# Attention block with gated FFN: batch 0's maxima ride in the query stack, batch 1's stack loads ahead of rows and weights, and the first step and the tail are reordered

**Profile.** The page is one execution under the profiler, slowest core; times in us unless marked ns, Lnnn a source line. Parts: engine busy times, 40 slices in busy tenths (PEclk is TensorE's granted clock), DMA queues, the critical chain, the costliest instruction groups (busy, mean ns, idle before and its releaser), DMA issues.

```text
span 228.5 us, 4989 instructions
## 1 busy us (share of the span) xinstructions
PE 188.7 (83%) x1841; PEld 115.7 (51%) x1849; DVE 161.3 (71%) x488; ACT 137.4 (60%) x240; POOL 73.3 (32%) x87
## 2 busy tenths in 40 slices
PE   8899885898997989888999999899979987761404
PEld 8555454345653456446656665665545564441202
DVE  2763571574989468987996889599789968249481
ACT  2336652451484298749777977887795588582340
POOL 6051647033149201860173128015511301301210
PEclk9999996758999599999999999999999999795575
DMA  5656999840114320451145225204500000000000
GB/s 171 215 146 176 295 232 354 202 130 19 52 55 125 87 66 3 134 134 41 45 133 136 83 56 150 63 21 128 137 20 3 4 6 17 0 10 8 0 18 18
DMA packets 19267, 21.11 MB, mean 92 GB/s; under 512 B 2388, under 2 KB 17172, under 8 KB 18988
## 3 DMA queue, kind: packets, MB, share of 16 engines
q1 hardware_dynamic: 18786, 20.60, 32.4%
q10 hardware_dynamic: 458, 0.20, 0.3%
HBM read 7.84 MB, written 0.82 MB: 38 GB/s over the span
## 4 chain that ended last, share of the span: by engine, by line
PE 53%; DVE 22%; issue 9%; DMA 5%; SPq 4%; ACT 4%; POOL 1%; POOLq 0%; DVEq 0%; ACTq 0%
PE ps_m L1288 8%; PE ps_o L1415 8%; PE ps_m L1312 8%; PE ps_s L1336 6%; PE ps_t L1393 6%; DVE mx L908 6%; DVE hb L1040 3%; PE ps_m L1300 3%; PE ps_m L1476 3%; PE ps_m L1440 2%; DMA w_sb<-wT 2%; DMA stk_q<-parts 2%; SPq L417 2%; PE ps_m L1459 2%; DVE yo L1048 1%
## 5 line engine op out<-in xcount | busy, mean ns | idle before, releaser
L683 ACT ACTIVATE pr<-ps_t 128x400 f32<-128x400 f32 (+1 forms) x96 | 47.5, 502 | 36.0 <-PE ps_t L1393 35.6
L908 DVE TENSOR_REDUCE mx<-ps_s 100x1 f32<-100x361 f32 x112 | 54.3, 525 | 4.4 <-PE ps_s L1336 3.1
L1415 PE MATMUL ps_o<-pr,va 128*32 128x100 f32 (+1 forms) x768 | 36.8, 270 | 3.0 <-ACT pr L683 2.9
L1336 PE MATMUL ps_s<-stk_k,stk_q 96*128 96x361 bf16 x112 | 33.0, 343 | 6.0 <-DVE mx L908 3.0
L1393 PE MATMUL ps_t<-stk_q,stk_k 98*128 98x100 bf16 (+1 forms) x384 | 33.4, 214 | 0.0
L1415 PEld LDWEIGHTS ps_o<-pr,va 128*32 128x32 f32 (+1 forms) x768 | 15.7, 111 | 28.9 <-issue 22.8
L1393 PEld LDWEIGHTS ps_t<-stk_q,stk_k 98*128 98x128 bf16 (+1 forms) x384 | 22.1, 100 | 13.4 <-issue 7.6
L1288 PE MATMUL ps_m<-ctx_sb,w_sb 128*128 128x361 f32 x64 | 24.9, 518 | 0.3 <-DMA ctx_sb<-ctxT 0.3
L1312 PE MATMUL ps_m<-w_sb,ctx_sb 128*128 128x256 f32 (+1 forms) x88 | 25.1, 413 | 0.0
L554 POOL TENSOR_TENSOR xb<-x,b2g 100x256 f32<-100x256 f32 x8 | 5.8, 728 | 55.3 <-DVE mvf L998 55.3
L633 ACT ACTIVATE kqf<-ps_m,col_sb 128x361 f32<-128x361 f32 x16 | 9.0, 564 | 18.0 <-PE ps_m L1288 18.0
(11 more groups left out here) (189 smaller groups left out, 324.9 us busy)
## 6 DMA issues: line engine op xcount, KB each, us to landing
stk_k<-parts SPq DMA_DIRECT2D x42, 180.5 KB, 2.8
stk_q<-parts SPq DMA_DIRECT2D x46, 64.0 KB, 2.4
ctx_sb<-ctxT SPq DMA_DIRECT2D x8, 361.0 KB, 3.7
stk_k<-parts SPq DMA_DIRECT2D x12, 90.2 KB, 2.2
w_sb<-wT SPq DMA_DIRECT2D x4, 256.0 KB, 5.1
w_sb<-w1T SPq DMA_DIRECT2D x1, 1024.0 KB, 9.7
w_sb<-w2T SPq DMA_DIRECT2D x1, 1024.0 KB, 7.2
out<-yo SPq DMA_DIRECT2D x8, 100.0 KB
```

Of the source, the lines that this page charges most:

```text
L683: nc.scalar.activation(pr[0:KEYS[c], u % 3, :], ps_t[0:KEYS[c], u % 2, 0:G * LQ], ACT.Exp, scale=SCALE).then_inc(exp_done, 1)
L908: V.reduce_max(mx[:, s:s + 1], ps_s[0:LQ, s % 3, 0:LK], AX_X).then_inc(s_read, 1)
L1336: MM(ps_s[:, s % 3, 0:LK], stk_q[0:TR, b % RING, s, :], stk_k[0:TR, b % RING, s, :], start=True, stop=True).then_inc(s_full, 1)
L1415: last = MM(ps_o[32 * j:32 * j + 32, g * LQ:(g + 1) * LQ], va[0:KEYS[c], b % 2, c, s, :], pr[0:KEYS[c], u % 3, j * LQ:(j + 1) * LQ], start ...
```

**Old kernel.**

- time, median of 3 runs: 238.75 us (231.78 to 240.81)
- profiled execution, its own time: 231.83 us
- its span: 228.5 us
- mean granted TensorE clock: 0.907
- TensorE matmul, busy: 188.7 us (83%)
- VectorE, busy: 161.3 us (71%)
- ScalarE, busy: 137.4 us (60%)
- GpSimd, busy: 73.3 us (32%)

**Reference program.**

```python
def act_quant(x):
    scale = 127.0 / jnp.clip(jnp.max(jnp.abs(x), axis=-1, keepdims=True), 1e-05)
    return jnp.clip(jnp.round(x * scale), -128.0, 127.0) / scale
def weight_quant(w):
    scale = 1.0 / jnp.clip(jnp.mean(jnp.abs(w)), 1e-05)
    return jnp.clip(jnp.round(w * scale), -1.0, 1.0) / scale
def bitlinear(x, w, b):                      # rmsnorm, both quantizations, product
    return jnp.einsum('bsd,fd->bsf', act_quant(rmsnorm(x)), weight_quant(w)) + b
def xattn(query, value):                     # q, k, v are split into 16 heads
    q, k, v = query @ wq.T + bq, value @ wk.T + bk, value @ wv.T + bv
    attn = softmax(einsum('bhqd,bhkd->bhqk', q, k) / 4, axis=-1)
    return einsum('bhqk,bhkd->bhqd', attn, v).reshape(b, -1, 256) @ dense.T + bd
x = x + tanh(g_xattn) * xattn(layernorm(x), ctx)           # x 8 x 100 x 256, ctx 8 x 361 x 256
n = layernorm(x)
x = x + tanh(g_ffn) * bitlinear(gelu(bitlinear(n, w1, b1)), w2, b2)   # 256 -> 1024 -> 256
```

**Patch.** Batch 0's negated maxima are transposed to partitions 96 and 97 (with zeros in 96 columns ahead of them) and written by ScalarE straight into the query stack's two spare rows, so batch 0's scores are one matmul of 98 rows like the others and the matmul of line 1390 is gone. Batch 1's keys and queries are split separately, and the row constants, W1 and W2 are issued after its stack. In step 0, units of work change place on TensorE and ScalarE. The product with the gate behind W2's scale moves to the end of step 1. In the tail, batch 7's residual and factor come before batch 6's, GpSimd's rounding of batch 7 moves to VectorE, batch 5's result leaves from a bank of `ps_s`, the last split is 3 to 5 instead of half to half, and matmuls whose result is not used (`fill`) are added. The semaphores `k0_*` are renamed `key_*`; the order of the two rotating PSUM banks follows the new order of work.

```diff
-        nm0 = sb("nm0", [LQ, NH, MR], BF16)
-        nm0T = sb("nm0T", [MR, NH // G, G * LQ], BF16)
+        nm0 = sb("nm0", [LQ, NH, TR + MR], BF16)
...
-        FIRST_BY = [4, 6, 8, 8, 10, 12, 14, 16]
+        FIRST_BY = [6, 8, 8, 8, 10, 12, 14, 16]
...
+        SPLIT = [(0, 3), (3, FCH)]
+        FILL = (8, 4, 6)
...
-                sp.dma_start(row_sb[:, D:R1], rows[D:R1].partition_broadcast(P)).then_inc(s_row, 16)
-                sp.dma_start(w1_sb[:, :, :], w1T).then_inc(s_w1, 16)
...
             def stack(b, part):
 
-                sp.wait_ge((p0_done, p1_done, p2_done)[part], b + 1)
+                if b == 1:
+                    sp.wait_ge((key_part, key_part1, key_part2)[part], 3)
+                else:
+                    sp.wait_ge((p0_done, p1_done, p2_done)[part], b + 1)
...
+                    sp.dma_start(row_sb[:, D:R1], rows[D:R1].partition_broadcast(P)).then_inc(s_row, 16)
+                    sp.dma_start(w1_sb[:, :, :], w1T).then_inc(s_w1, 16)
                     sp.dma_start(w_sb[:, 3], wT[:, 3]).then_inc(s_wd, 16)
-                    sp.dma_start(w2_sb[:, :, :], w2T).then_inc(s_w2, 16)
-                    sp.dma_start(row_sb[:, R1:R1 + F], rows[R1:R1 + F].partition_broadcast(P)).then_inc(s_b1, 16)
                 if st.maxs and b >= 0:
                     maxima(b + 1, st)
+                if b == 0:
+                    sp.dma_start(row_sb[:, R1:R1 + F], rows[R1:R1 + F].partition_broadcast(P)).then_inc(s_b1, 16)
+                    sp.dma_start(w2_sb[:, :, :], w2T).then_inc(s_w2, 16)
...
+            def second_split(st):
+                q = slice(CH * LK, CH * KQ)
+                k = slice(0, CH * LK)
+                gp.wait_ge(key_part2, 2)
+                gp.wait_ge(key_part, 3)
+                nc.gpsimd.tensor_tensor(res[:, k], kqf[:, 1, k], parts[:, 0, k], ALU.subtract).then_inc(key_res, 1)
+                gp.wait_ge(first_stacked, FIRST_STACKS)
+                gp.wait_ge(free[st.bank("Q")], st.before("Q") + 1)
+                nc.gpsimd.tensor_copy(parts[:, 0, q], kqf[:, 1, q]).then_inc(p0_done, 1)
+                gp.wait_ge(p0_done, 2)
+                nc.gpsimd.tensor_tensor(res[:, q], kqf[:, 1, q], parts[:, 0, q], ALU.subtract).then_inc(r1_done, 1)
+                gp.wait_ge(key_part1, 3)
+                nc.gpsimd.tensor_tensor(parts[:, 2, k], res[:, k], parts[:, 1, k], ALU.subtract).then_inc(key_part2, 1)
+                gp.wait_ge(p1_done, 2)
+                nc.gpsimd.tensor_tensor(parts[:, 2, q], res[:, q], parts[:, 1, q], ALU.subtract).then_inc(p2_done, 1)
...
-                    residue(1, 1)
-                    residue(1, 2)
+                    second_split(st)
                     x_roots()
-                    gate_biases()
-                    x_bias(0)
...
+                    gate_biases()
+                    x_bias(0)
...
+            def second_keys_part0(st):
+                k = slice(0, CH * LK)
+                act.wait_ge(free[st.bank("K0")], st.before("K0") + 1)
+                act.wait_ge(free[st.bank("K1")], st.before("K1") + 1)
+                act.wait_ge(first_stacked, FIRST_STACKS)
+                act.wait_ge(late_part0, LATE_PART0)
+                nc.scalar.activation(parts[:, 0, k], kqf[:, 1, k], ACT.Copy).then_inc(key_part, 1)
+            def second_keys_part1():
+                k = slice(0, CH * LK)
+                act.wait_ge(key_res, 3)
+                wait_stacks(act, 0)
+                nc.scalar.activation(parts[:, 1, k], res[:, k], ACT.Copy).then_inc(key_part1, 1)
+            def second_queries_part1():
+                q = slice(CH * LK, CH * KQ)
+                act.wait_ge(r1_done, 2)
+                nc.scalar.activation(parts[:, 1, q], res[:, q], ACT.Copy).then_inc(p1_done, 1)
...
-                nc.scalar.activation(nm0T[:, g, :], ps[0:MR, 0:G * LQ], ACT.Copy).then_inc(free[st.bank(f"m{g}")], 1)
+                first = FIRST[g * G]
+                nc.scalar.activation(stk_q[TR:TR + MR, 0, first:first + 2 * G - 1:2, 0:LQ],
+                                     ps[TR:TR + MR, 0:G * LQ].rearrange("r (h q) -> r h q", q=LQ), ACT.Copy
+                                     ).then_inc(free[st.bank(f"m{g}")], 1)
...
+                        second_keys_part0(step_before(st))
                     if b == 0 and u == 3:
-                        part1(1)
+                        second_keys_part1()
                     if b == 0 and u == 4:
+                        second_queries_part1()
+                    if b == 0 and u == 5:
                         k_evict(2, st, "K0")
-                    if b == 0 and u == 4:
+                    if b == 0 and u == 8:
                         act.wait_ge(s_row, 16)
                         nc.scalar.activation(tg[:, :], gates, ACT.Tanh).then_inc(tanh_done, 1)
-                    if b == 0 and u in (8, 10):
-                        magnitudes(0, u // 10)
+                    if b == 0 and u in (10, 11):
+                        magnitudes(0, u - 10)
...
+                V.memset(nm0[:, :, :], 0.0).then_inc(nm0_zeroed, 1)
...
+                values(1, STEPS[2], "V01")
...
-                    link(V.tensor_tensor(wdeq[:, o], wmean[:, o], tg[:, 1:2], ALU.mult))
...
+                if b == 1:
+                    link(V.tensor_tensor(wdeq[:, 1:2], wmean[:, 1:2], tg[:, 1:2], ALU.mult))
...
+            def five_result():
+                dv.wait_ge(five_full, 1)
+                dv.wait_ge(out_done[1], 16 * 2)
+                V.scalar_tensor_tensor(out=yo[:, 1], in0=ps_s[0:LQ, 1, 0:D], scalar=dq[:, 1:2], in1=xb2[:, 1],
+                                       op0=ALU.mult, op1=ALU.add).then_inc(y_ready, 1)
             def tail(st):
                 b = st.n
 
-                dv.wait_ge(sq_done, b)
-                v6 = fct[:, 0, 7:8]
-                link(V.tensor_scalar(v6, ss[:, :], 1.0 / F, EPS, ALU.mult, ALU.add))
-                factor(0, v6, big[:, 1:2], 1.0, six_factor)
                 residual(b, st)
-
-                link(V.bn_stats(bstf[:, :], x1[:, b % 2]), lambda: step_size(0, 1))
+                link(V.bn_stats(bstf[:, :], x1[:, b % 2]))
                 V.bn_aggr(mvf[:, :], bstf[:, :]).then_inc(mean_ready, 1)
                 dv.wait_ge(mean_ready, b + 1)
                 v7 = fct[:, 1, 7:8]
                 link(V.tensor_scalar(v7, mvf[:, 1:2], 1.0 + EPS, EPS * EPS, ALU.mult, ALU.add), lambda: centre(b))
                 place = [0]
 
-                def between():
+                def top7():
                     place[0] += 1
                     if place[0] == 1:
                         V.reduce_max(big[:, 0:1], xc[:, :], AX_X, apply_absolute_value=True)
 
-                factor(1, v7, big[:, 0:1], 1.0, factors, between)
-                step_size(1, 0)
+                factor(1, v7, big[:, 0:1], 1.0, factors, top7)
+                dv.wait_ge(factors, b + 1)
+                link(V.tensor_scalar(xq[:, :], xc[:, :], fct[:, 1, 3:4], ROUND, ALU.mult, ALU.add))
+                V.tensor_scalar(q1[:, :], xq[:, :], 1.0, -ROUND, ALU.mult, ALU.add).then_inc(q1_ready, 1)
+                dv.wait_ge(sq_done, b)
+                v6 = fct[:, 0, 7:8]
+                link(V.tensor_scalar(v6, ss[:, :], 1.0 / F, EPS, ALU.mult, ALU.add), lambda: step_size(1, 0))
+                factor(0, v6, big[:, 1:2], 1.0, six_factor)
+                five_result()
+                step_size(0, 1)
...
+                V.tensor_copy(q2T[:, :, 0:LQ], ps_s[:, 0, :].bitcast(BF16)[:, 0:FCH * LQ].rearrange(
+                    "p (c q) -> p c q", c=FCH)).then_inc(six_q2T, 1)
...
-                if b == 0:
-                    MM(ps_t[:, u % 2, 0:G * LQ], ones_row[:, 0:P], nm0T[:, g, :], start=True, stop=False)
                 for j in range(G):
-                    s, rows_ = (FIRST[g * G + j], TR) if b == 0 else (g * G + j, TR + MR)
+                    s = FIRST[g * G + j] if b == 0 else g * G + j
                     last = MM(ps_t[:, u % 2, j * LQ:(j + 1) * LQ],
-                              stk_k[0:rows_, b % RING, s, KOFF[c]:KOFF[c] + P], stk_q[0:rows_, b % RING, s, 0:LQ],
-                              start=(b != 0), stop=(b != 0 or j == G - 1))
+                              stk_k[:, b % RING, s, KOFF[c]:KOFF[c] + P], stk_q[:, b % RING, s, 0:LQ],
+                              start=True, stop=True)
...
+            def third_step(st):
+                for u in range(UNITS):
+                    if u in (3, 6, 9):
+                        first_mT(u // NC, st)
+                        if u == 3:
+                            values(1, st, 0)
+                        if u == 6:
+                            keys(2, st, "K1")
+                        mix(0, u - 1, st)
+                    scores_k(0, u)
+                    if u == 0:
+                        queries(1, step_before(st))
+                    if u == 4:
+                        values(1, st, 1)
+                    if u == 5:
+                        keys(2, st, "K0")
+                        xT(2, st)
```

(86 more changed lines are left out.)

149 lines of the change are left out of this document (63 added, 86 removed).

**Effect.** Faster: a run takes 5.5% less time than it did.

The changed kernel takes 218.81 us (median of 4 runs, 218.19 to 220.08); the kernel before, measured beside it, took 231.78 to 240.81 us. The ratio is 0.9446, with a 95% interval of 0.9372 to 0.9521: 5.5% faster, some 12.8 us off the 231.8 us of undisturbed runs of before, which are those that the ratio compares. The profiled executions took 231.83 and 220.08 us, with spans of 228.5 and 218.3 us.

A forecast was written before the change was run, and what follows sets the result against it. TensorE was taken to set the pace in the first step, and a serial VectorE chain the tail. 231.8 minus 5, 2 and 1.5 is about 223.3 us; forecast 223.5 us, range 216 to 231.5.

The forecast's parts named there:

- the three places: First step, second step and tail of the kernel, forecast to save 5, 2 and 1.5 us.
- First step: Batch 0's attention: twelve matmuls gone, up to 4.1 us, and waits gone or hidden; about 5 of possible 8 us saved.
- A better clock after the stack: TensorE in the first step: clock after the wait for batch 1's stack, 0.67 over 40 to 50 us, better kept.
- Second step: W2's scale product, 2.53 us on the chain, moves to the step's end: 2 us less.
- Tail: Serial VectorE chain: batch 7's residual 2 us earlier, about 1.3 us given back, fillers some 0.8 us; net 1.5 us.
- Filler matmuls: In the tail, they should hold the clock up for the last eight matmuls, 1.88 us before, saving some 0.8 us.
- The way to slower: W1 and W2 load too late, ScalarE waits: two waits of 6 us and lower clock give 238 us; slower, chance 0.06.

The follow-up runs named there:

- the early stack alone: Kernel before, with batch 1's keys split from its queries and row constants, W1 and W2 loaded behind its stack; ratio to before 0.9755.
- the rows alone: Kernel before, with batch 0's maxima written into the query stack's rows and the twelve matmuls of line 1390 gone; ratio to before 0.9707.

**Why the prediction was right, and where its sizes were off.**

The change was forecast as faster, 223.5 us with a range of 216 to 231.5; it took 218.81 us, a ratio of 0.9446. The direction and the three places hold. The sum was too small: 8.5 us were forecast, and about 11.1 us come from the mechanisms (6.26 in the first step, 1.84 in the second, 3.04 in the tail). The main cause is the first step of attention: up to the moment when VectorE copies batch 0's transposed context, 6.26 us went, from 57.22 to 50.96 us, 3.75 us of it work that TensorE no longer does and 2.49 us idle time that it no longer has, at equal mean clock (0.83 and 0.84).

- **First step, forecast 5 of a possible 8 us, measured 6.26.** It was said that the twelve matmuls that added batch 0's maxima are worth up to 4.1 us, that the wait of 2.35 us for batch 1's stack goes, that waits for the copied maxima get hidden, and that VectorE and ScalarE then bind, so that 5 us are left. The first three show: 3.75 us less work at this clock, a stack wait of 0.33 us, one wait of 0.54 us for the copies. The fourth doesn't: of the 32.96 us up to the mark VectorE was busy for 20.66 and ScalarE for 17.01 us, and TensorE still for 29.80, so the cut to 5 us was 1.3 us too deep. The price of 4.1 us, 0.34 us for each matmul, was too high at full clock: without eight of them TensorE was busy 1.84 us less, 0.23 us each, since the times of the rows overlap (one began at 33.97 us for 0.34 us, the next at 34.24 us).
- **How the 6.26 us divides.** With the maxima in the stack's rows alone, the mark moved by 0.52 us: ahead of the stack's wait TensorE had 1.84 us less work, but came to that wait only 0.07 us earlier, having idled longer for the maxima and their copies. With the early stack alone the mark moved by 3.26 us, and with both by 3.15 us; TensorE then waited three times 0.59 us for the copies of the maxima, besides waits for VectorE's maxima, and was idle for 5.48 us in all, hardly less than the 5.65 us before the change. The new order of units, which puts mixes, values and keys into those waits, brought the idle time to 3.16 us and the mark down by the other 3.11 us. With rows and W1 loaded ahead of the stack again in the changed kernel, the wait came back at 3.75 us and the mark moved 2.05 us later. These shares come from single traces in which the clock of the stretch lay between 0.83 and 0.91, so each may be off by up to 2.5 us (an estimate: 0.07 of clock over 36 us). Whole times compared at equal mean clock, an estimate from a line through twenty runs of the kernel before, put more on the two parts: 1.9 us for the rows alone, 3.4 us for the early stack alone and 5.0 us for both, which would leave 1.3 us for the new order. No run has the new order alone. The split into busy and idle time of the traces before and after the change, at equal clock, is the firmest.
- **A better clock after the stack, forecast, did not show.** Between 40 and 50 us it was 0.67 before and 0.51 after, and from the end of the stack's wait to the mark 0.69 and 0.70. The same instructions as after, in the kernel that differs only in the tail, ran at 1.00 there, behind a wait for the stack of 0.94 us, and reached the mark at 47.54 us. So the wait did not decide the clock, and where the low clock falls stays open.
- **Second step, forecast 2 us, measured 1.84.** The product of W2's scale with the gate, one column, took 2.52 us in the middle of step 1; the prediction took off its time without saying why it was so long. Put back into the changed kernel, it took 2.51 us and ended with the second of two GpSimd instructions; step 1 was then 23.40 us at full clock, against 21.56 us, and two more kernels on either side gave 23.40 and 21.57 us. The Trainium skill, "SBUF — State Buffer", section "SBUF: two separate sides", says that of a VectorE instruction with two SBUF inputs and a GpSimd instruction that reads SBUF, whichever starts first holds a shared pair of ports for its whole length and the other waits. The trace agrees: moved to a time at which GpSimd is idle, the same product takes 0.16 us. The traces before and after differ by 4.16 us in this step; the other 2.3 us is a stretch of low clock (0.87) that lay in step 1 before, and steps 2 to 7 gave 2.73 us back in the trace after, nearly all of it to low clock (0.72 in the step of batch 7, against 0.90, and 0.92 in that of batch 6, against 1.00). Over the whole span the two nearly cancel.
- **Tail, forecast 1.5 us, measured 3.04.** The residual of batch 7 was to come 2 us earlier, and came 2.45 us earlier after batch 7's mark (1.63 instead of 4.08 us). The factor of batch 6 ahead of the hidden rows was to give back 1.3 us, and from the rounded input of batch 7 to its hidden rows it took 3.07 instead of 1.98 us, 1.1 us. The term that was missing is between the two: from the residual's start to the rounded input passed 4.45 instead of 5.71 us, 1.26 us less, since batch 6's step size no longer stands in between, the centring beside a busy GpSimd took 0.92 us and now takes 0.34 us, and the rounding is VectorE's own next instruction. The last 0.4 us came behind the hidden rows (10.29 instead of 10.71 us). The tail is the steadiest of the three: without its reordering it took 22.47 to 22.86 us in four traces, with it 18.64 to 19.67 us in four, though no run undoes the reordering alone.
- **Filler matmuls, forecast 0.8 us, worth 0.2 us in the trace after.** They did bring the clock up, 1.03 us instead of 1.88 us for the last eight matmuls. What the prediction left out is that they stand in TensorE's program: the six last ones ran at the low clock, took 2.76 us and delayed the transposes by 0.6 us. Without any filler the tail took 19.67 us instead of 19.44 us. Where the six ran at full clock, in the kernel with rows and W1 ahead of the stack again, they took 1.46 us, delayed nothing, and the tail took 18.64 us, 1.0 us less than without any filler. Their worth hangs on a clock that the prediction could not foresee.
- **The way to slower did not come.** W1 was issued at 30.53 us instead of 20.93 us and landed in 7.0 instead of 9.7 us; ScalarE started on it at 38.50 us, ahead of the 42.96 us of before, without a wait in front, and on W2 at 57.72 us, also without one.

What is left of the 12.8 us beyond these 11.1 us, 1.7 us, is less than runs of the changed kernel differ by (1.89 us); from end to end the two profiled executions differ by 10.7 us. At equal mean clock the whole change comes to 9.9 us, and to 12.7 us without the fillers, which raise the changed kernel's mean clock.

**What to carry to other kernels.**

Work that is taken off the busiest engine is worth little as long as that engine waits for others at the next turn: here eight matmuls fewer, 1.84 us, brought it 0.07 us forward. Free the transfer, take off the work, and reorder what is left into the remaining waits; don't expect the first two to help each other. In an in-order program, look at what stands on the other engine beside a tiny instruction that takes microseconds, and move it. Where the clock wanders between runs, compare stretches with the same mean clock, or split them into busy and idle time, before a gain is given to a cause.

**What the runs showed of the hardware.**

- TensorE's granted clock (1.00 is 2.4 GHz, 0.50 is 1.2 GHz, a mean between them a mix of the two) falls in other places from run to run of the same instructions. The changed kernel and the one without fillers are alike up to the tail; from 18 us to batch 0's mark the one had a mean clock of 0.84 and took 32.96 us, the other 1.00 and 29.55 us. Over whole runs of the kernel without fillers the mean clock lay between 0.887 and 0.946, and the span between 220.2 and 211.9 us.
- VectorE's product began at 68.40 us, while GpSimd was in one instruction (67.13 to 69.03 us), and was not done until the next one, which began at 68.99 us, had ended too (70.91 us): a VectorE instruction that has waited through one GpSimd instruction can be held up by the next one as well. In five traces with the product in this place it took 2.51 or 2.52 us and ended within 0.03 us of the second GpSimd instruction.
- With no edit to its loads, the last piece of batch 1's query stack took 5.37 us from issue to landing in one trace and 8.20 us in another (the kernel before, and the same with the maxima in the stack's rows).
- At full clock, step 1 took 23.40 us in all three traces with the product in its old place and 21.56 to 21.57 us in all three with it moved. The clock was low (0.51) between 40 and 50 us in the trace after although TensorE was busy for 9.57 of these 10 us.
